# Mixture-of-experts blocks of 64 tokens, paired on the column halves of TensorE, in a fused attention and expert kernel

## The diff under test

Experts get blocks of 64 places, 23 of them, in 12 units of two (the last has one). A unit's two blocks sit side by side in the stationary operand's columns: tokens are the stationary operand (64 columns each) and the weights stream through, 512 columns at a time for G and U, to partitions 0 to 63 and 64 to 127 of PSUM. The hidden rows then have tokens on partitions, and a new step hT transposes them for dn. Six weight places take the place of four; loads of the first 8 are issued by SyncE, those of the others by GpSimd. The rows of the stacks are interleaved (part g on partitions g, g+6, ...) where they were 16 in a row. The ones in the stack come from a memset of GpSimd at the start, the rows of the maxima are sent by ScalarE's queue, and the filling of the DRAM buffer is a step of its own (fill), later and in one transfer. The low parts of W, za, zb and zc can be computed by VectorE or GpSimd, as the list says. The whole list of steps is new.

```diff
-NB = E + (TOP * S - 1) // P
-XR, YR, JR = 4, 4, 4
-RAW = 4
+BT = 64
+FURTHER = S // BT - 1
+NB = E + (TOP * S - E) // BT
+NU = (NB + 1) // 2
+BLOCKS = [tuple(j for j in (2 * u, 2 * u + 1) if j < NB) for u in range(NU)]
+XR, YR, JR = 4, 4, 2
+RAW = 6
...
-    sa sb sa sa W sc k sa o o sa sa sb k v sb wf sb o o ew v W sb sa sc W mp sb W vf vf kv mx k oT q sa sa W sa zb sa
...
-    rms res xm y W W W W v k oT mT mT kv logits oT q q rank top scatter scatter W W v o o scatter v o o scatter k k
-    scatter q oT oT kv W k scatter scatter y scatter y places v W k jT jT ew jT q ew G W U G U dn jT G o o ew jT U G
...
+    ln ln1 xn xs xs xs xs xn wf xn xn x2T x2T wf xT W/dve W xT W qf wf kf kf v v vf vf k k W W/dve qf kv q q sa sa sa
+    sa sb xb sb sa sb sb sc sc sc W W v v sa sc W sb sb sb sb sa sa mp W k k o o o sb o mx kv sa W W/dve W W q sa oT
+    ew oT sa zb/pool zb/pool zb/pool sa sa k zb/pool sb sc sc za sb sb za/pool zc sb sb q za/pool sb zc/pool za/pool
...
+    logits ew top q W v rank scatter scatter scatter scatter k scatter scatter scatter oT o o o o q v k scatter oT oT
+    kv v y v y W k jT W/dve W q G U jT W/dve W jT o hT k W places dn ew G ew put o U jT G U hT jT o o dn put hT kv q
...
+            def load_expert(j):
+                if j >= RAW:
+                    w.on("pe", ("dn", (j - RAW) // 2))
+                elif j == 1:
+                    for b in range(2):
+                        sp.wait_ge(stacks_in[b], STACKED)
+                elif j in (2, 3):
+                    w.on("pe", LAST_Z)
+                elif j in (4, 5):
+                    w.on("pe", ("AV", PAIRS - 1))
+                sp.dma_start(raw_e[SLOT[j]], we[j * P:(j + 1) * P]).then_inc(raw_e_in[SLOT[j]], 16)
...
-                    to = (qstack, kstack)[n][FD * g:FD * (g + 1), heads, :]
+                    to = (qstack, kstack)[n][g:STACK:6, heads, :]
...
-                    if s == ("W", 1, 2):
-                        sp.wait_ge(constants, CONSTANTS)
-                        sp.dma_start(by_rows(x_places)[:, :, 0:D], zeros[:].unsqueeze(1).to_broadcast([P, NB, D])).then_inc(zeroed, 16)
-                        sp.dma_start(by_rows(x_places)[:, :, D:XW], blank[:]).then_inc(zeroed, 16)
+                elif kind == "fill":
+                    sp.wait_ge(constants, CONSTANTS)
+                    sp.dma_start(by_rows(x_places), empty_row[:].unsqueeze(1).to_broadcast([P, NU, XW])).then_inc(zeroed, 16)
...
+                    for c in range(DC):
+                        for a, j in enumerate(BLOCKS[u]):
+                            half = slice(a * BT, (a + 1) * BT)
+                            last = nc.tensor.matmul(to[half, :], jT[:, u % JR, c, half], expert_weight(j, n, DC)[:, c, :],
+                                                    start=c == 0, stop=c == DC - 1)
+                elif kind == "hT":
+                    u = s[1]
+                    w.on("dve", ("U", u))
+                    rows = slice(0, BT * len(BLOCKS[u]))
                     for i in range(IC):
-                        last = plain(to[:, i * P:(i + 1) * P], lambda c: weights[:, c, i * P:(i + 1) * P], lambda c: jT[:, j % JR, c, :], DC)
+                        last = nc.tensor.transpose(to[:, i * P:i * P + rows.stop], hidden[rows, u % 2, i * P:(i + 1) * P],
+                                                   ident[rows, rows])
                 elif kind == "dn":
...
-                    last = plain(to[:, 0:D], lambda c: hT[:, j % 2, c * P:(c + 1) * P], lambda c: weights[:, c, :], IC)
+                    u = s[1]
+                    w.on("act", ("hT", u))
+                    for i in range(IC):
+                        for a, j in enumerate(BLOCKS[u]):
+                            half = slice(a * BT, (a + 1) * BT)
+                            last = nc.tensor.matmul(to[half, 0:D], hT[:, u % 2, i * P + a * BT:i * P + (a + 1) * BT],
+                                                    expert_weight(j, 2, IC)[:, i, :], start=i == 0, stop=i == IC - 1)
...
+                    for a in range(PARTS):
+                        to = qstack[STACK + a:STACK + a + 1, b * GH:(b + 1) * GH, :].rearrange("a h (i s) -> a (h i) s", s=P)
+                        rows = slice(a * GH * NT, (a + 1) * GH * NT)
+                        act.dma_start(to, m_rows[rows, b, :]).then_inc(m_in[b], 16)
```

More of the change, by code:

```diff
@@ L48 @@
 TOP = 2
-NB = E + (TOP * S - 1) // P
-XR, YR, JR = 4, 4, 4
-RAW = 4
+BT = 64
+FURTHER = S // BT - 1
+NB = E + (TOP * S - E) // BT
+NU = (NB + 1) // 2
+NF = 2 * NU - E
+BLOCKS = [tuple(j for j in (2 * u, 2 * u + 1) if j < NB) for u in range(NU)]
+XR, YR, JR = 4, 4, 2
+RAW = 6
 SLOT = [j % RAW for j in range(NB)]
-USE = [j // RAW + 1 for j in range(NB)]
+USE = [sum(SLOT[i] == SLOT[j] for i in range(0 if j < E else E, j + 1)) for j in range(NB)]
 XW = D + 4
-ROWS = TOP * S + S + NB * P
+ROWS = TOP * S + S + NU * P
 MASKED = -3.0e38
+ONE_TWICE = float(np.array([0x3F803F80], np.uint32).view(np.float32)[0])
 EPS = 1e-05
@@ L98, in all_steps @@
         **{s: [(s, p) for p in range(PAIRS)] for s in ("sc", "zc", "AV")},
-        **{s: [(s,)] for s in ("ln", "ln1", "km", "xb", "rms", "xm", "logits", "top", "rank", "places", "res")},
+        **{s: [(s,)] for s in ("ln", "ln1", "xb", "rms", "xm", "logits", "top", "rank", "places", "res", "fill")},
         "scatter": [("scatter", n, t) for n in range(TOP) for t in tiles],
-        **{s: [(s, j) for j in range(NB)] for s in ("ew", "jT", "G", "U", "dn", "put")},
+        "ew": [("ew", j) for j in range(NB)],
+        **{s: [(s, u) for u in range(NU)] for s in ("jT", "G", "U", "hT", "dn", "put")},
     }
+LOW_BY = {"W": "pool", "za": "dve", "zb": "dve", "zc": "dve"}
 def order():
     steps = all_steps()
-    out = [steps[s].pop(0) for s in SCHEDULE.split()]
+    out, low = [], {}
+    for token in SCHEDULE.split():
+        kind, _, engine = token.partition("/")
+        step = steps[kind].pop(0)
+        out.append(step)
+        if kind in LOW_BY:
+            low[step] = engine or LOW_BY[kind]
     assert not any(steps.values()), {s: n for s, n in steps.items() if n}
-    return out
+    return out, low
 ENGINES = {
-    "ln": "dve act", "ln1": "dve", "xs": "dve", "xn": "act", "km": "dve", "xb": "pool", "wf": "act dve", "x2T": "pe act dve", "xT": "pe act dve",
-    "qf": "pe act dve", "kf": "pe act dve", "vf": "pe act dve", "W": "act pool",
+    "ln": "dve act", "ln1": "dve", "xs": "dve", "xn": "act", "xb": "pool", "wf": "act dve", "x2T": "pe act dve", "xT": "pe act dve",
[1 row of a table added]
     "k": "pe act", "v": "pe act", "q": "pe act", "kv": "pe dve", "o": "pe dve", "oT": "pe act dve", "y": "pe dve",
     "sa": "pe dve", "sb": "pe dve", "sc": "pe dve", "mp": "dve", "mx": "pe act",
[1 row of a table removed]
[1 row of a table added]
     "foT": "pe act", "yf": "pe dve", "rms": "dve act", "xm": "dve", "mT": "pe act", "logits": "pe dve",
-    "top": "act dve", "rank": "pe dve", "scatter": "pool", "places": "dve", "res": "pool", "ew": "pool",
-    "jT": "pe dve", "G": "pe act", "U": "pe dve", "dn": "pe act", "put": "pool", "fin": "dve",
+    "top": "act dve", "rank": "pe dve", "scatter": "pool", "places": "dve", "res": "pool", "ew": "pool", "fill": "",
+    "jT": "pe dve", "G": "pe act", "U": "pe dve", "hT": "pe act", "dn": "pe act", "put": "pool", "fin": "dve",
 }
@@ L123 @@
 FETCHES = ("scatter", "ew", "put")
+Z_KINDS = ("za", "zb", "zc")
 DVE_ALONE = ("kv", "o", "y", "sa", "sb", "sc", "AV", "yf", "logits", "rank", "jT", "U")
@@ L129, in takes_part @@
         return s[2] % 2 == 1
-    return e in ENGINES[s[0]].split()
-ORDER = order()
+    return e in ENGINES[s[0]].split() or e == LOW.get(s)
+ORDER, LOW = order()
 OWN = {e: [s for s in ORDER if takes_part(e, s)] for e in ("pe", "act", "dve", "pool")}
@@ L229, in program @@
         rest_f = exps[:, ER * S:ER * S + S]
-        vf = sb("vf", [P, NT, FH, PARTS, FD + 1], BF16)
+        vf = exps_vf[:, ER * S + 4 * 5 * S // 2:].bitcast(BF16).rearrange("p (t h a d) -> p t h a d", t=NT, h=FH, a=PARTS)
         minus_max = sb("minus_max", [P, FH, NT])
-        m_rest = sb("m_rest", [P, GH, NT])
+        m_rest = bias[:, D - GH * NT:D].rearrange("p (h i) -> p h i", h=GH)
         m_parts = sb("m_parts", [P, 2, PARTS, GH, NT], BF16)
         m_rows = sb("m_rows", [P, 2, P], BF16)
-        fsum = sb("fsum", [P, GH, FD + 1])
+        fsum = bias[:, 0:GH * (FD + 1)].rearrange("p (h d) -> p h d", h=GH)
         frec = sb("frec", [P, GH])
-        foT = exps[:, EALL + 3 * TOP * S:EALL + 3 * TOP * S + DC * S].rearrange("p (c s) -> p c s", c=DC)
-        raw_e = [qk_parts[:], stack[0][:, 0:EALL], stack[1][:, 0:EALL], exps[:, 0:EALL]]
+        foT = exps[:, 2 * EALL:2 * EALL + DC * S].rearrange("p (c s) -> p c s", c=DC)
+        spare = sb("spare", [P, EALL])
+        raw_e = [spare[:], qk_parts[:], stack[0][:, 0:EALL], stack[1][:, 0:EALL], exps[:, 0:EALL], exps[:, EALL:2 * EALL]]
         xj = stack[0][:, EALL:EALL + XR * D].rearrange("p (n d) -> p n d", d=D)
```

(85 more changed lines are left out.)

123 lines of the change are left out of this document (58 added, 65 removed), and 3 rows, old and new, of the table ENGINES.

## The computation

```python
def _L0_attn_ref(hidden_states, Wq, Wk, Wv, Wo, bo):      # 512 x 256 per core, INNER = 2048
    q = relu(proj(Wq)); k = relu(proj(Wk)); v = proj(Wv)
    kv = einsum('bhsd,bhse->bhde', k, v)
    qkv = einsum('bhsd,bhde->bhse', q, kv)
    normalizer = clip(einsum('bhsd,bhd->bhs', q, k.sum(axis=2)), 1e-06, None)
    return (qkv / normalizer[..., None]).reshape(b, s, INNER) @ Wo + bo
...
def _moe(x_flat, Wr, Wg, Wu, Wd):                          # E = 8, TOP_K = 2, INTER = 512, HID = 256
    top_logits, top_idx = jax.lax.top_k(x_flat @ Wr.T, TOP_K)
    probs = jax.nn.softmax(top_logits, axis=-1)
    ...
    y = einsum('ehi,eti->eth', Wd, silu(hg) * hu)          # hg = Wg x, hu = Wu x, for each expert
    return einsum('eth,te->th', y, cw)
...
x = rmsnorm(x, w_ln1) -> q, k, v -> causal softmax attention -> + residual
x = residual + _moe(rmsnorm(x, w_ln2))
...
out = x + linear_attention(layernorm(x)) + softmax_attention_and_moe(layernorm(x))
```

## The kernel as it stood

| | before |
|---|---|
| time, median of 3 runs | 323.77 us (321.72 to 324.05) |
| span of the profiled execution (slowest core) | 322.0 us |
| spans of the 8 cores | 310.3 to 322.0 us |
| TensorE busy | 274.1 us (85%), 2291 matmuls |
| VectorE, ScalarE, GpSimd busy | 167.3, 128.7, 87.2 us |
| moved by DMA | 45.99 MB, mean 143 GB/s |
| chain that ended last | TensorE 67%, VectorE 8%, DMA 8%, SyncE's queue 5%, GpSimd 5% |

### Its profile

The page is one execution under the profiler, slowest core; times in us unless marked ns, Lnnn a source line. Parts: engine busy times, 40 slices in busy tenths (PEclk is TensorE's granted clock), DMA queues, the critical chain, the costliest instruction groups (busy, mean ns, idle before and its releaser), DMA issues.

```text
span 322.0 us, 5706 instructions; the slowest of 8 cores (310.3 to 322.0 us)
## 1 busy us (share of the span) xinstructions
PE 274.1 (85%) x2291; PEld 250.2 (78%) x2291; DVE 167.3 (52%) x390; ACT 128.7 (40%) x242; POOL 87.2 (27%) x103
## 2 busy tenths in 40 slices
PE   0785199940999999999997999599999999999972
PEld 0575079930797999998996999489999999999971
DVE  3797759970689977957665642202222221223134
ACT  2934022420678687889337451221112132221110
POOL 7083012401103003204045068113032044431120
PEclk9999579995799999999999999969999999999999
DMA  6929999997101101302611222487489569795034
GB/s 145 201 53 160 132 148 204 205 149 164 35 0 35 35 6 33 100 3 65 231 35 59 75 62 90 88 255 260 201 279 362 242 217 328 266 335 210 18 98 131
DMA packets 23066, 45.99 MB, mean 143 GB/s; under 512 B 6560, under 2 KB 15776, under 8 KB 21120
## 3 DMA queue, kind: packets, MB, share of 16 engines
q1 hardware_dynamic: 19632, 19.00, 31.5%
q0 software_dynamic: 3264, 26.63, 22.8%
q10 hardware_dynamic: 144, 0.00, 0.0%
HBM read 36.87 MB, written 5.55 MB: 132 GB/s over the span
## 4 chain that ended last, share of the span: by engine, by line
PE 67%; DVE 8%; DMA 8%; SPq 5%; POOL 5%; ACT 3%; issue 2%; ACTq 0%; DVEq 0%
PE ring L539 34%; PE ring L534 20%; PE ring L560 3%; PE ring L565 3%; SPq L341 3%; PE ring L682 3%; PE ring L568 2%; POOL Wa_lo L478 2%; DMA kstack<-qk_parts 2%; POOL x_places L485 2%; DMA qstack<-m_rows 2%; PE ring L544 2%; DVE qk_parts L922 2%; DMA qstack<-x_places 1%; DMA x_rows<-x 1%
## 5 line engine op out<-in xcount | busy, mean ns | idle before, releaser
L478 POOL TENSOR_TENSOR Wa_lo<-raw_a,Wa_hi 128x512 fp32r<-128x512 f32 x32 | 42.2, 1332 | 126.0 <-ACT Wa_hi L742 125.9
L742 ACT ACTIVATE exps<-ring 128x512 f16<-128x512 f32 (+1 forms) x97 | 52.5, 612 | 49.8 <-PE ring L539 34.2
L534 PE MATMUL ring<-Wa_hi,xT_hi 128*128 128x256 f32 x128 | 38.1, 298 | 1.2 <-POOL Wa_lo L478 1.2
L983 DVE TENSOR_TENSOR exps<-exps 128x512 f16<-128x512 f32 x40 | 27.2, 687 | 22.0 <-ACT exps L742 21.8
L534 PE MATMUL ring<-Wa_lo,xT_hi 128*128 128x256 f32 x128 | 36.2, 283 | 0.0
L534 PE MATMUL ring<-Wa_hi,xT_lo 128*128 128x256 f32 x128 | 36.1, 282 | 0.0
L1085 DVE TENSOR_TENSOR exps<-ring,exps 128x512 f32<-128x512 f32 x15 | 10.4, 692 | 44.0 <-PE ring L539 44.0
L742 ACT ACTIVATE Wa_hi<-raw_a 128x512 fp32r<-128x512 f32 x32 | 19.6, 629 | 26.2 <-DMA raw_a<-wa 25.7
L876 DVE TENSOR_REDUCE minus_max<-ring 128x1 f32<-128x384 f32 (+3 forms) x56 | 26.4, 530 | 2.2 <-PE ring L568 2.2
L534 PEld LDWEIGHTS ring<-Wa_hi,xT_hi 128*128 128x128 f32 x128 | 24.4, 191 | 2.2 <-issue 1.6
L560 PE MATMUL ring<-kstack,qstack 96*128 96x256 bf16 (+3 forms) x64 | 16.5, 343 | 10.7 <-DMA kstack<-qk_parts 10.5
(11 more groups left out here) (207 smaller groups left out, 649.8 us busy)
## 6 DMA issues: line engine op xcount, KB each, us to landing
raw_a<-wa SPq DMA_DIRECT2D x32, 256.0 KB, 3.4
qk_parts<-we POOLq DMA_DIRECT2D x2, 1536.0 KB, 12.9
qstack<-we POOLq DMA_DIRECT2D x2, 1536.0 KB, 8.5
kstack<-we POOLq DMA_DIRECT2D x2, 1536.0 KB, 10.4
exps<-we POOLq DMA_DIRECT2D x2, 1536.0 KB, 11.9
x_places<-zeros SPq DMA_DIRECT2D x1, 1920.0 KB, 24.8
qstack<-x_places SPq DMA_DIRECT2D x15, 128.0 KB, 4.1
qstack<-qk_parts SPq DMA_DIRECT2D x12, 128.0 KB, 6.4
```

What stands on the lines that cost most here:

```text
L478: last = nc.gpsimd.tensor_tensor(Wa[1][:, c % 2, j, :], raw_a[:, j, :], Wa[0][:, c % 2, j, :].bitcast(F32), ALU.subtract)
L534: last = nc.tensor.matmul(to, left(a, c), right(b, c), start=n == 0, stop=n == len(pairs) - 1)
L742: return nc.scalar.activation(to, src, func, **kw)
L983: last = nc.vector.tensor_tensor(lo, ex[:, Z_AT[s] % ER, :], hi, ALU.subtract)
```

## Expected

TensorE, busy 274 of 322 us, was taken to set the end. 323.8 us less 18 (waits), 3 (clock) and 2 (expert work), plus 1 (weights), gave 302 us, range 289 to 322 us.

## Measured

Change in run time: -8.3%.

| | before | after |
|---|---|---|
| time, slowest core | 323.91 us | 302.15 us (median of 6, 295.77 to 324.3) |
| ratio of undisturbed runs | | 0.917, 95% interval 0.910 to 0.924 |
| span of the profiled execution | 322.0 us | 293.8 us |
| TensorE busy | 274.1 us | 263.5 us |
| TensorE not busy (span less busy) | 47.9 us | 30.3 us |

The kernel is faster by 8.3%, about 27 us. In three of the six runs after, a pair of cores or a whole die ran at a lower clock, as cores 0 to 3 mostly did in the experiments; the ratio leaves such runs out, the median of 302.15 us has them in it, and the experiments give the mean span of cores 4 to 7 beside the slowest core.

A forecast was written before the change was run, and what follows sets the result against it.

The forecast's parts named there:

- three waits removed: Early TensorE waits for maxima's rows (11.4 us), stacks (10.5 us) and sorted tokens (4.3 us): 18 of 26 us gained.
- the clock: Granted clock below full where TensorE idles at the early waits: perhaps 3 us more gained.
- the expert blocks: Expert stage: 15 old blocks at 82 us become 12 units of 6.7 us, 80 us; 2 us gained.
- the weight loads: Expert stage: 23 loads in place of 15, 129 us at 280 GB/s, hidden but for about 1 us lost.
- the four new transposes: Expert stage, transposes of the hidden rows: 0.85 us of each pair's 6.7 us.
- the halves cost together about what one block costs: Expert products on TensorE: if both halves run together, a pair's products cost 3 x 1.75 us.
- the early start of the stage and the six places: Expert weights: some 33 us of projections moved into the stage and six places loaded early hide the loads.
- strongest rival: Expert products: halves do not overlap in one queue, 5.2 us more per pair, about 360 us; slower by over 1% 0.10.

## Looking back

### Why the prediction was right, and where its steps were off

The kernel before was held by TensorE, which was busy for 274 of 322 us, and the forecast was 302 us: 18 us from three waits removed, 3 us from the clock, 2 us from the expert blocks, 1 us lost to the weight loads. The kernel after takes 0.917 of the time before (0.910 to 0.924), about 297 us; the median of all its runs is 302.15 us. Direction and size were right, and the main term, the early waits, was sized well. That the forecast meets the median to 0.2 us is luck: by the ratio it is 5 us too high, and the terms for the clock, the expert work and the start were each off by 3 to 5 us.

**Main cause: the new order of the steps keeps TensorE fed where it stood still, and fewer, paired expert units take work off it.** Between 20 and 80 us TensorE stood idle for 23.2 us before and for 1.0 us after. With the new order and the paired blocks, but the stack rows, the filling and the maxima's rows as before, the kernel took 305.3 us against 326.4 us on the same chip, 21 us less (26 us on cores 4 to 7). With these three transfers changed, in the old order and with the old blocks, it took 316.5 us against 322.8 us, 6.3 us less (7.9 us on cores 4 to 7). That 21 and 6.3 add up to the whole 27 is partly chance: on cores 4 to 7 the two add to 34 us. And the 6.3 us may be too little for what the transfers can do in the old order, since in that run a new wait of 4.3 us stood 8 us behind the moved filling, with half clock behind it.

With blocks of 128 in the new order the time fell only to 0.971 of before (0.957 on cores 4 to 7), so 13 to 17 us of the kernel after hang on its 12 units in place of 15; in the traces TensorE's work for them is 73.3 against 84.7 us. That is measured against blocks with the new transposes, in a list of steps that was stretched for them; against the old form, whose blocks cost 5.5 us each, some 7 us of TensorE's work are saved. The order by itself was not run alone, and neither was the placing of conversions on VectorE and GpSimd that came with it.

**Waits: the size was right, half of the reason was not needed.** The forecast took the waits for the maxima's rows (11.4 us), the stacks (10.5 us) and the sorted tokens (4.3 us) and gave back 18 of these 26 us, for shorter and moved transfers as much as for projections put in the gaps. All three are gone, and one of 2.2 us for the maxima's rows of the other 8 heads has come (issued at 76.8 us, while the filling, issued at 61.4 us, took 22.2 us). Others took part of it back, 3.5 us of issue, 2.0 us for weights and 2.9 us at the start, and TensorE's idle time in all fell from 47.9 to 30.3 us, by 17.6 us. The faster stack transfers were not needed for it: with the stack rows alone put back 16 in a row their transfers took medians of 7.6 and 7.4 us in place of 2.5 and 2.4 us, the longest wait for them seen was 1.5 us, and the time was 0.92 of before. What counts there is that other matmuls stand in front of the wait. The filling and the maxima's rows do count, for 5.2 us. In the kernel before these rows were ready at 64.1 us but issued only at 72.4 us, behind loads of weights in SyncE's queue; with the rows sent by ScalarE and the filling moved, in the old order, that wait was gone.

**Clock: sized at 3 us, measured at 6.6 us.** Behind each long gap the granted clock is at half, 1.2 GHz in place of 2.4 GHz, and stays there for some microseconds of work. In the kernel before:

```profile
78.00:84.00 6.00, 4.30 (x20) 2.73 (x21) 2.35 (x4) 1.60 (x3) 1.57 (x2) 0.50 0.14 46
84.00:90.00 6.00, 6.00 (x43) 5.22 (x42) 4.07 (x10) 4.62 (x9) 0.00 (x0) 0.90 0.19 46
208.00:214.00 6.00, 4.91 (x16) 3.96 (x17) 1.89 (x8) 0.60 (x1) 1.14 (x2) 0.51 0.79 183
```

The wait of 11.4 us ended at 79.7 us, and the clock was at 0.50 up to 84 us while TensorE worked. Busy time times (1 less the granted clock), summed over windows of 2 us, gives 8.2 us lost on the slowest core before and 1.6 us after. A gap costs its own length and 2 to 3 us more; the forecast left the second part too small.

**Expert work: sized at 2 us, measured at about 7 us.** A unit of two blocks was put at 6.7 us and took 6.1 us, with some 0.2 us more lost at the changes to the halves; the term that was too large is the four new transposes, which take 0.45 us and not the 0.85 us they were given. 12 units take about 75 us against 82 us for the old 15 blocks. That the halves cost together about what one block costs was right: their matmuls start 0.01 us apart. The Trainium skill gives, in "TensorEngine Tiling (Array Packing)", Theoretical Speedup, up to twice the rate where a dimension is 64 or less; the trace agrees, with 3.59 us for G and U of two blocks of 64, where one block of 128 took 1.86 us for one of the two before.

**Weights: hidden, as forecast.** 57.3 MB in place of 46.0 MB are moved, and the only wait that shows for it is 2.0 us, where the forecast had 1 us. Its reason, the early start of the stage and the six places, was not tried by itself.

**The start was missed.** The forecast had no term for it. The first matmul comes at 11.85 us in place of 8.95 us, 2.9 us lost. The ones of the stack now come from a memset of GpSimd, and a VectorE instruction on the way to the first matmul stands beside it. The timeline of the kernel after:

```profile
6.98 3.51 POOL L502 MEMSET kstack<- 128x4096 f32 x1
...
7.27 3.25 DVE L954 TENSOR_SCALAR squares<-moments 128x4 f32<-128x4 f32 x1
...
10.54 0.16 DVE L955 SCALAR_TENSOR_TENSOR squares<-squares,moments 128x4 f32<-128x4 f32 x1
```

The same instruction on 4 columns took 0.17 us before (7.43 to 7.60 us); now it ends 0.03 us after the memset. That the memset is the cause is read from these rows and was not tried by itself. The Trainium skill, in "SBUF — State Buffer", section "SBUF: two separate sides", has the two engines share a pair of ports, which a GpSimd instruction or a VectorE instruction of certain forms holds to its end while the other is blocked; the rows agree, with 3.25 us, though none shows that this instruction is of such a form.

**The way to the other side was not there.** The forecast's strongest rival had each product split into two instructions in one queue, so that the halves would not overlap, for 360 us. With all products of one half put in front of those of the other, the case that such a queue would punish most, one run took 303.2 us: the second half does not wait for the first half's whole row of eight instructions, but starts beside the fifth.

Summed, the slowest core's span changed by -20.3 us in the waits after the first matmul (all that the profile lists, 32.4 to 12.1 us), -6.6 us by the clock, -7 us of expert work and +2.9 us at the start, together -31 us; the spans differ by 28.2 us, so about 3 us of the sum stay unexplained.

### What to carry to other kernels

When the busiest engine has a few long waits near the start, look first at what independent work can stand in front of them: here the new order removed a wait for stacked rows that faster transfers had only shortened, from 10.5 to 4.4 us. When a small transfer is late, look at what stands ahead of it in its queue, and at where a large transfer goes when it is moved: moving the filling ended one wait, and a new one of 4 to 5 us came up behind its new place. Count a gap of TensorE at its length and the work at half clock behind it. Stationary operands of 64 columns can be paired on the halves of TensorE for little more than the price of one (6.1 against 5.6 us here), if the second half's matmuls follow within a few instructions.

### What was not expected of the hardware

- Two column halves of TensorE overlap even when their instructions are not next to each other: four in a row of each cost G and U 1.9 us in 42.6 us; eight in a row cost dn 7.7 us in 22.5 us.
- A VectorE instruction on 4 columns lasted 3.25 us beside a GpSimd memset of 3.51 us, and 0.17 us without it.
- Besides half clock after gaps the windows show a granted clock of 0.81 in stretches in which TensorE has no gap. In the old order with the three transfers changed, core 3 had it from 208 to 222 us with TensorE busy for all 14 us. In the new order with the stack rows as before, each of cores 0 to 3 had it for some 70 us, in nearly the same stretches, and cores 4 to 7 never. The Trainium skill, "TensorE: Matmul & The Clock Gate", "Seeing it yourself", has a limit of 13/16 for a whole die once three of its cores run dense matmuls; the traces agree as to the value, and here as to the die. With all three transfers as before cores 2 and 3 had it for some 70 us and cores 0 and 1 for less than 30 us, which is not the whole die.
- Transfers inside SBUF of 128 KB each took medians of 7.6 and 7.4 us with 16 neighbouring partitions as their goal, and of 2.5 and 2.4 us with every sixth partition, in the same order of steps (slowest cores).
